# Filler products of 512 columns in five places of the start of a macaron layer, and TensorE's registers for the first tiles read earlier

## The chip, the cores and the metric

The kernel runs on one core of one Trainium2 chip. The metric is the time of one execution on the device in microseconds (us), the median of several runs. The kernel computes in 32-bit floats.

## The reference

```
x = x + 0.5 * ffn(layernorm(x))      # mixture of 8 experts, 2 picked per token
x = x + attention(layernorm(x))      # 16 heads, softmax over the queries
x = x + 0.5 * ffn(layernorm(x))

# ffn, per token: probs = softmax(flat @ Wr + br); vals, idx = top_k(probs, 2)
# out = sum over the 2 experts of w_e * (gelu(flat @ W1[e] + b1[e]) @ W2[e] + b2[e])
```

x is [2, 1024, 128]: 2048 tokens of 128 numbers. An expert's middle layer has 512 columns. Only the first feed-forward part, and of it mainly the routing, lies where the change is made.

## The kernel before, in words

The tokens of each batch half form a set: sets 0 and 1 in the first feed-forward part, 2 and 3 in the last. A set has 1024 tokens, 8 groups of 128. For each set the kernel finds the two experts of every token, sorts the 2048 picks by expert into 23 tiles of 128 rows (`TILES`), and works through the tiles; both sets of a part make a stage of 46 tiles. What follows names the engines by their programs: PE (`tensor_program`), ACT (`scalar_program`), DVE (`vector_program`), POOL (`pool_program`), SP (`sync_program`). There is no scheduler: each engine executes its own written order, and they meet at semaphores.

**Start, set 0.** SP loads the tokens, the constants with the identity (`s_id`), the router's weights (`s_wr`). DVE takes the statistics, POOL the inverse root (L1258, L1260), DVE scales (L914). PE transposes two groups of four tiles (`forward`, L466), ACT copies them out (L728), PE computes the router's logits in 8 products of 8 columns (`logits`, L473; each is two records in the trace, as for all such 32-bit products), DVE picks the experts in 13 small operations (`route_pick`, L940 to L965). PE then counts the picks with nine products (`rank`, L479 and L481), DVE copies the counts (`rank_copy`, L970) and places the picks (`route_place`, L978 to L996), which gives each token its two rows (`spos`, `r_pos`) and each of the 23 tiles its expert (`ste`, `r_te`). Between picking and the copy of the counts DVE scales set 1 (L914). Before it picks at all, DVE also waits for POOL's patterns and numbers (`s_pat`, `s_ids`):

```
            dve.wait_ge(s_pat, 2)
            dve.wait_ge(s_ids, 1)
            dve.wait_ge(s_id, 16)
            dve.wait_ge(s_br, 16)
            route_pick(0)
            scaled(1, 0)
            scaled(1, 1)
            rank_copy(0)
            route_place(0)
```

`numbers` is the last of what POOL does ahead of the sends: its copies into `xa` (L1252) follow the inverse roots of both sets.

**Sends.** POOL scatters the tokens into `slots` by 16 indirect transfers a set (`send`, L1284), set 0 and then set 1, back to back. After the 14th of set 0 it releases `s_near` (L1334). Behind the 32 sends its queue holds the scatters of the stage's results, one a tile (`scatter`, L1292).

**The first quad.** SP loads four tiles at a time, a quad, from `slots` once all 16 sends of the set have landed (`load_quad`, L330). PE transposes a quad (`turn`, L499), ACT copies it (`turned_quad`, L750) and copies each tile's expert weights (`weights`, L767).

**The stage.** Per tile PE computes four hidden products (`hidden`, L516), DVE adds the bias (L1066), ACT applies the gelu (L775), PE computes four output products (`output`, L529), DVE adds the second bias (L1079), POOL scatters. PE's order is hidden(J), every fourth time the turn of the next quad, output(J - 2). The results have a ring of 16, the quads one of 10. From tile 28 on, DVE also adds the results of set 0 to the tokens (L1029), for which SP loads the picked rows (`load_picked`) once all 23 of its scatters have landed. `output` needs the tile's expert as a number in a register: PE reads 23 of them in `hidden` when a set begins (J % TILES == 0), after the wait for `r_te`. For set 0 this is behind `turn(0)` in PE's program.

**The filler.** `warm_up` (L644) makes products that nothing reads: the matrix of ones as weights, 128 columns of `below`, into PSUM bank 3. It stands behind the second rank and behind the wait for `s_near`; `WARM = 20` of them.

The order of PE's first part is written out by hand: forward(0), logits(0), rank(0), forward(1), logits(1), rank(1), the filler, stage(0). Everything behind the first stage (attention, second stage) is untouched.

Of the kernel before, what the change touches and what calls it, by code (L numbers as in the profile page):

```python
# [4 lines left out]
F32 = mybir.dt.float32  # L5
# [6 lines left out]
P = 128  # L12
# [6 lines left out]
E, M = 8, 512  # L19
# [20 lines left out]
TILES = 2 * HT + E - 1  # L40
# [8 lines left out]
WITHIN = "a tile's expert is a count of E - 1 comparisons"  # L49
# [4 lines left out]
LOGITS, PICKED, RANKED, PLACED, SENT = 2, 3, 5, 6, 4  # L54


WARM = 20

BASE = 16512

# [1 line left out]
def macaron_kernel(nc, x, cst, wqk, wv, wo, wr, br, w1, b1, w2, b2, out):  # L62
    ctx = ExitStack()
    with ctx:
        def sem(name):
            return ctx.enter_context(nc.semaphore(name))
# [3 lines left out]
        def bank(b, n=1):  # L70
            return ps[:, b * 512:(b + n) * 512]
# [27 lines left out]
        ones = z.put("ones", [P, P], F32R)  # L99
        below = z.put("below", [P, P], F32R)  # L100
# [21 lines left out]
        ste = z.put("ste", [P, 2, QT * QUADS], I32)  # L122
# [105 lines left out]
        r_sel, r_rank, r_rk, r_pos, r_te = (sem(n) for n in ("r_sel", "r_rank", "r_rk", "r_pos", "r_te"))  # L228
# [23 lines left out]
        def tile_of(J):  # L252

            s, j = divmod(J, TILES)
            q, tt = divmod(j, QT)
            return s, s * QUADS + q, tt

        def quad_size(Q):
            return min(QT, TILES - Q % QUADS * QT)
# [12 lines left out]
        def logit_cols(s):  # L272
            return bank((7, 6, 4, 7)[s])[:, 0:HT * E]

        def rank_cols(s):
            return bank((7, 6, 5, 7)[s])[:, HT * E:(2 * HT + 1) * E]

        def forward_bank(s, g):
            return ((4, 5), (0, 1), (4, 5), (7, 7))[s][g]
# [182 lines left out]
        def tensor_program(pe):  # L462
            def forward(s, g):
                pe.wait_ge(r_xn, 2 * s + g + 1)
                for t in range(TPG):
                    last = nc.tensor.transpose(bank(forward_bank(s, g))[:, t * P:(t + 1) * P],  # L466
                                               xa[s][:, 0, g * TPG + t, 0:D], ident)
                last.then_inc(r_fwd, 1)

            def logits(s):  # L470
                pe.wait_ge(r_xf, 2 * s + 2)
                for t in range(HT):
                    last = nc.tensor.matmul(logit_cols(s)[:, t * E:(t + 1) * E], xf2[:, t, :], wr_sb[:, :],  # L473
                                            start=True, stop=True)
                last.then_inc(r_logit, 1)

            def rank(s):
                pe.wait_ge(r_sel, s + 1)
                nc.tensor.matmul(rank_cols(s), below[:, :], sel[:, s % 2, :], start=True, stop=False)  # L479
                for j in range(1, HT + 1):  # L480
                    last = nc.tensor.matmul(rank_cols(s)[:, j * E:], ones[:, :], sel[:, s % 2, 0:(HT + 1 - j) * E],  # L481
                                            start=False, stop=(j == HT))
                last.then_inc(r_rank, 1)
# [6 lines left out]

            expert = {}

            def turn(Q):
                f = Q // (2 * QUADS)
                pe.wait_ge(s_xs[Q % XRING], 16 * (Q // XRING + 1))
                if Q:
                    pe.wait_ge(s_xT, Q)
                for tt in range(quad_size(Q)):
                    last = nc.tensor.transpose(bank(4)[:, tt * P:(tt + 1) * P], xs[f][:, Q % XRING, tt, 0:D], ident)  # L499
                last.then_inc(s_xt, 1)  # L500

            def hidden(J):
                s, Q, tt = tile_of(J)
                f = s // 2
                if J % TILES == 0:
                    pe.wait_ge(r_te, s + 1)
                    _, expert[s] = nc.values_load_multi_w_load_instructions(
                        ste[0:1, s % 2, 0:TILES], engines=[mybir.EngineType.PE], min_val=0, max_val=E - 1,
                        skip_runtime_bounds_check_because=WITHIN)
                if tt == 0:  # L510
                    pe.wait_ge(s_xT, Q + 1)
                if J >= HRING:
                    pe.wait_ge(s_pre, J - HRING + 1)
                pe.wait_ge(s_wt, J + 1)
                for mc in range(MC):
                    last = nc.tensor.matmul(bank(J % HRING)[:, mc * P:(mc + 1) * P],  # L516
                                            wt[f][:, J % WRING, mc * P:(mc + 1) * P],
                                            xT[f][:, Q % 2, tt * P:(tt + 1) * P], start=True, stop=True)
                last.then_inc(s_h, 1)

            def output(J):
                s = J // TILES
                f = s // 2
                pe.wait_ge(s_gel, J + 1)
                if J >= 2:
                    pe.wait_ge(s_ysb, J - 1)
                e = expert[s][J % TILES]
                for mc in range(MC):
                    last = nc.tensor.matmul(y_cols(J), gel[f][:, J % HRING, mc * P:(mc + 1) * P],  # L529
                                            e2[f][:, bass.ds(e * (MC * D) + mc * D, D)],  # L530
                                            start=(mc == 0), stop=(mc == MC - 1))
                last.then_inc(s_y, 1)

            def beside(J):
                f, j = divmod(J, STAGE)
                if f == 0:
                    for g in range(2):
                        if j == NORMED + 5 + 2 * g:
                            if g:
                                pe.wait_ge(n_lo, 1)  # L540
                            turned(0, g)
                else:
                    for g in range(2):
                        if j == g:
                            pe.wait_ge((r_res, r_xf)[g], (4, 2 * 3 + 1)[g])
                            forward(3, g)
                    if j == LOGITS:
                        logits(3)
                    if j == RANKED:
                        rank(3)  # L550

            def stage(f):
                first = f * STAGE
                if f == 0:
                    turn(0)
                for J in range(first, first + STAGE + 2):
                    if J < first + STAGE:
                        s, Q, tt = tile_of(J)
                        hidden(J)
                        if tt == 1 and Q + 1 < 2 * (f + 1) * QUADS:  # L560
                            turn(Q + 1)
                        beside(J)
                    if J == first + 2:
                        pe.wait_ge(s_e2[f], 16)
                    if J >= first + 2:
                        output(J - 2)
# [71 lines left out]
                                                start=(p == 0), stop=(p == NP - 1))  # L638
                last.then_inc(r_back, 1)

            def warm_up(n, w):

                for _ in range(n):
                    nc.tensor.matmul(bank(3)[:, 0:w.shape[1]], ones[:, :], w, start=True, stop=True)  # L644


            pe.wait_ge(s_id, 16)
            forward(0, 0)
            forward(0, 1)
            pe.wait_ge(s_wr, 16)  # L650
            logits(0)
            pe.wait_ge(s_pat, 2)
            pe.wait_ge(s_ids, 1)
            rank(0)
# [1 line left out]
            forward(1, 1)  # L656
            logits(1)
            rank(1)
            pe.wait_ge(s_near, 1)
            warm_up(WARM, below[:, :])  # L660
            stage(0)


# [566 lines left out]

        def pool_program(pool):
            def patterns():
                nc.gpsimd.memset(ones[:, :].bitcast(F32), 1.0)
                nc.gpsimd.memset(blank[:, :], 0.0).then_inc(s_pat, 1)
                nc.gpsimd.iota(home[:, :, :], [[N, 2], [P, HT]], base=0, channel_multiplier=1)
                nc.gpsimd.iota(steps_i[:, :], [[1, QT * QUADS]], base=0, channel_multiplier=0)
                nc.gpsimd.iota(full_i[:, :], [[P, HT]], base=0, channel_multiplier=0).then_inc(s_iota, 1)
                pool.wait_ge(s_pat, 1)
                nc.gpsimd.memset(blank[:, D:D + 1].bitcast(I32), BLANK)
                pool.wait_ge(s_zero, 1)  # L1240
                nc.gpsimd.memset(blanks[:, :].rearrange("p (j r) -> p j r", r=ROW)[:, :, D].bitcast(I32), BLANK)
                nc.gpsimd.affine_select(below[:, :], ones[:, :], [[1, P]], ALU.is_gt, 0.0, base=0,
                                        channel_multiplier=-1).then_inc(s_pat, 1)
# [117 lines left out]
            for j in range(SENT, STAGE):  # L1361
                scatter(STAGE + j)

        s_zero, s_near = sem("s_zero"), sem("s_near")
        r_gate, s_gated, s_iota = sem("r_gate"), sem("s_gated"), sem("s_iota")
        SUM_STEP, SEND_STEP = 6, 10

# [18 lines left out]
        @block.tensor  # L1386
        def _(pe):
            tensor_program(pe)
# [38 lines left out]
```

## Time and profile before

| | us |
|---|---|
| median of 3 runs | 671.6 |
| lowest, highest | 670.13, 672.28 |
| the profiled execution's own time | 671.36 |
| its span | 669.6 |

The profile is one execution by the hardware profiler, in microseconds from the start of its span. A row of the timeline has the start, the time from the first start to the last end, the engine, the line of the kernel, what is written from what, the shape and the number of instructions, and in brackets how long the engine was idle before and what released it. A row of the chain has a start, the time until the chain's next piece, and what ran or was waited for; "issue" is time for which the profile shows no cause. In the stretches the granted clock is TensorE's, 1.00 being 2.4 GHz and 0.50 being 1.2 GHz. The time of an execution is a little longer than its span (here by 1.8 us).

### The profile page before, as it was taken

How to read it: one execution, taken by the hardware profiler on the slowest of the kernel's cores; microseconds unless marked ns; L12 is line 12 of the kernel's file. 1: busy time of each engine (PE TensorE's matmuls, PEld its weight loads, DVE VectorE, ACT ScalarE, POOL GpSimd, SP SyncE). 2: the span in 40 equal slices, each digit the busy share in tenths (PEclk: the TensorE clock that was granted, in tenths of full speed). 3: DMA queues.
4: the chain of work that ended last, by engine and by line, in shares of the span. 5: the costliest groups of instructions: out<-in, count | busy, mean ns of one | idle time of the engine just before them, and what ended most of it. 6: DMA issues, size and time to landing. Idle time of an engine off the chain costs nothing.

```text
span 669.6 us, 12064 instructions
## 1 busy us (share of the span) xinstructions
PE 607.4 (91%) x3668; PEld 366.2 (55%) x3668; DVE 500.2 (75%) x1187; ACT 474.6 (71%) x804; POOL 245.3 (37%) x370
## 2 busy tenths in 40 slices
PE   3539999998999999999999899999999997999990
PEld 2539999985233332333497223333333386999990
DVE  6523646767899999999746899999999923754563
ACT  3306766655899999999523789999999923666661
POOL 4477645640165311111240015531111111477761
PEclk9999999999899999999999899999999998999996
DMA  7835403038971111010018512112110060013423
GB/s 227 334 99 177 124 27 87 31 109 282 185 125 63 64 64 47 18 64 0 1 45 282 209 64 87 55 49 65 63 64 1 24 194 2 31 50 106 126 69 95
DMA packets 53073, 63.68 MB, mean 95 GB/s; under 512 B 6749, under 2 KB 37862, under 8 KB 52756
## 3 DMA queue, kind: packets, MB, share of 16 engines
q1 hardware_dynamic: 48020, 54.47, 27.5%
q0 software_dynamic: 4992, 8.45, 3.9%
q8 instruction: 32, 0.52, 0.3%
q14 instruction: 29, 0.24, 0.1%
HBM read 38.94 MB, written 25.77 MB: 97 GB/s over the span
## 4 chain that ended last, share of the span: by engine, by line
PE 82%; DVE 6%; DMA 4%; issue 4%; POOL 2%; ACT 1%; SPq 1%; ACTq 0%; DVEq 0%; POOLq 0%
PE ps L617 35%; PE ps L605 12%; PE ps L529 11%; PE ps L516 11%; PE ps L636 4%; PE ps L473 2%; DVE ef L1133 1%; PE ps L499 1%; DMA yl<-picked 1%; DMA ks<-qk_parts 1%; POOL slots L1284 1%; PE ps L481 1%; PE ps L590 1%; DMA picked<-ysb,xs 1%; POOL picked L1292 1%
## 5 line engine op out<-in xcount | busy, mean ns | idle before, releaser
L1133 DVE TENSOR_SCALAR_CACHE_REDUCE ef<-ps 128x1024 f32<-128x1024 f32 x256 | 306.9, 1214 | 11.5 <-PE ps L605 5.9
L824 ACT ACTIVATE ef<-ef,nmax 128x1024 f32<-128x1024 f32 x256 | 293.9, 1148 | 14.8 <-DVE ef L1133 8.6
L617 PE MATMUL ps<-ef,vs 128*64 128x512 f32 x1024 | 251.2, 612 | 0.2
L1317 POOL TENSOR_TENSOR vs<-V,rsum 128x128 f32<-128x128 f32 x128 | 51.1, 400 | 274.8 <-DVE rsum L1139 274.8
L617 PEld LDWEIGHTS ps<-ef,vs 128*64 128x64 f32 x1024 | 63.6, 137 | 122.8 <-issue 109.3
L1292 POOL DMA_INDIRECT picked<-ysb,xs x92 | 90.3, 982 | 65.1 <-DVE ysb L1079 49.9
L1066 DVE TENSOR_TENSOR pre<-ps,bias 128x512 f32<-128x512 f32 x92 | 63.3, 689 | 58.0 <-PE ps L516 50.0
L605 PE MATMUL ps<-qs,ks 64*128 64x512 f32 x512 | 99.5, 449 | 6.3 <-DVE ef L1133 4.6
L775 ACT ACTIVATE gel<-pre 128x512 f32<-128x512 f32 x92 | 57.8, 628 | 63.8 <-DVE pre L1066 62.8
L516 PE MATMUL ps<-xT,wt 128*128 128x128 f32 x736 | 100.4, 281 | 2.2 <-ACT wt L767 1.8
L605 PEld LDWEIGHTS ps<-qs,ks 64*128 64x128 f32 x512 | 40.4, 186 | 111.7 <-DVE ef L1133 104.9
L529 PE MATMUL ps<-e,gel 128*128 x736 | 97.9, 277 | 0.5 <-ACT gel L775 0.5
L516 PEld LDWEIGHTS ps<-xT,wt 128*128 128x128 f32 x736 | 92.6, 198 | 3.0 <-ACT xT L750 1.8
L529 PEld LDWEIGHTS ps<-e,gel 128*128 128x128 f32 x736 | 90.2, 193 | 0.7 <-issue 0.7
L1284 POOL DMA_INDIRECT slots<-xa,spos x64 | 63.3, 990 | 30.6 <-issue 26.0
L767 ACT ACTIVATE wt<-e 128x512 f32 x92 | 56.5, 616 | 4.0 <-issue 4.0
L1079 DVE TENSOR_TENSOR ysb<-ps,b2bc 128x128 f32<-128x128 f32 x92 | 26.6, 290 | 30.4 <-PE ps L529 30.4
L824 ACT ACTIVATION_READ_ACCUMULATOR ef<-ef,nmax 128x1 f32 x256 | 47.7, 186 | 0.0
L750 ACT ACTIVATE xT<-ps 128x512 f32<-128x512 f32 (+1 forms) x24 | 13.7, 572 | 26.9 <-PE ps L499 26.5
L636 PE MATMUL ps<-wo_sb,oT 128*128 128x128 f32 x256 | 29.4, 276 | 1.6 <-ACT oT L829 1.6
L636 PEld LDWEIGHTS ps<-wo_sb,oT 128*128 128x128 f32 x256 | 28.9, 192 | 3.3 <-issue 3.3
L1139 DVE RECIPROCAL rsum<-esum 128x2 f32<-128x2 f32 x128 | 20.5, 160 | 2.6 <-ACT ef L824 2.5
(112 smaller groups left out, 395.3 us busy)
## 6 DMA issues: line engine op xcount, KB each, us to landing
e<-in_w SPq DMA_DIRECT2D x4, 2048.0 KB, 8.5
qs<-qk_parts SPq DMA_DIRECT2D x32, 256.0 KB
ks<-qk_parts SPq DMA_DIRECT2D x32, 256.0 KB
xs<-slots SPq DMA_DIRECT2D x20, 258.0 KB, 4.8
yl<-picked SPq DMA_DIRECT2D x16, 256.0 KB, 3.9
qk_parts<-sthi SPq DMA_DIRECT2D x16, 256.0 KB, 3.6
qk_parts<-stlo SPq DMA_DIRECT2D x16, 256.0 KB, 4.2
slots<-blanks SPq DMA_DIRECT2D x2, 1483.5 KB, 11.1
```

The source lines that it names most:

```text
L516: last = nc.tensor.matmul(bank(J % HRING)[:, mc * P:(mc + 1) * P], wt[f][:, J % WRING, mc * P:(mc + 1) * P], xT[f][:, Q % 2, tt * P:(tt + ...
L529: last = nc.tensor.matmul(y_cols(J), gel[f][:, J % HRING, mc * P:(mc + 1) * P], e2[f][:, bass.ds(e * (MC * D) + mc * D, D)], start=(mc == ...
L605: last = nc.tensor.matmul(bank(slot_bank(u) + half), ks[rows, k % 2, m * P:(m + 1) * P], qs[rows, k % 2, half * 512:(half + 1) * 512], sta ...
L617: last = nc.tensor.matmul(bank(6 + half)[x * VD:(x + 1) * VD, :], vs[:, t % VRING, x * VD:(x + 1) * VD], ef[:, (2 * t + x) % ERING, half * ...
L636: last = nc.tensor.matmul(bank(outproj_bank(b, g))[:, tt * D:(tt + 1) * D], oT[:, p, j * P:(j + 1) * P], wo_sb[:, p, :], start=(p == 0), s ...
L767: nc.scalar.activation(wt[f][:, J % WRING, :], e1[f][:, bass.ds(expert[s][J % TILES] * M, M)], ACT.Copy).then_inc(s_wt, 1)
L775: nc.scalar.activation(gel[f][:, J % HRING, :], pre[f][:, J % 2, :], ACT.Gelu).then_inc(s_gel, 1)
L824: nc.scalar.activation(ef[:, c, :], ef[:, c, :], ACT.Exp, scale=-1.0, bias=nmax[:, c:c + 1], accum_out=esum[:, c:c + 1]).then_inc(s_exp, 1)
L1066: nc.vector.tensor_tensor(pre[f][:, J % 2, :].rearrange("p (c t) -> p c t", c=MC), bank(J % HRING).rearrange("p (c t) -> p c t", c=MC), bi ...
L1133: nc.vector.tensor_scalar(ef[:, c, :], bank(slot_bank(u), 2), -1.0, None, ALU.mult, ALU.min, accum_out=nmax[:, c:c + 1]).then_inc(s_max, 1)
L1284: nc.gpsimd.indirect_dma_start(slots[s], bass.IndirectOffsetOnAxis(spos[:, s % 2, k, t:t + 1], 0), xa[s][:, k, t, 0:ROW], None, bounds_che ...
L1292: nc.gpsimd.indirect_dma_start(picked[s], bass.IndirectOffsetOnAxis(xs[f][:, Q % XRING, tt, D:D + 1].bitcast(I32), 0), ysb[f][:, J % YRING ...
```

## The change

Filler products become 512 columns wide (the ones, read four times over), and stand in five places instead of one: 14 ahead of the wait for the identity, as soon as POOL has written the ones; 2 between the first transposes and the wait for the router's weights; 12 behind the logits of set 0; 18 where the 20 stood; 3 behind the turn of the first quad. PE reads the registers of set 0 behind the second rank, ahead of the wait for `s_near`. A semaphore `s_ones` is added.

```diff
-WARM = 20
+WARM = (14, 2, 12, 18, 3)
...
+            def load_experts(s):
+                pe.wait_ge(r_te, s + 1)
+                _, expert[s] = nc.values_load_multi_w_load_instructions(
+                    ste[0:1, s % 2, 0:TILES], engines=[mybir.EngineType.PE], min_val=0, max_val=E - 1,
+                    skip_runtime_bounds_check_because=WITHIN)
...
             def hidden(J):
                 s, Q, tt = tile_of(J)
                 f = s // 2
-                if J % TILES == 0:
-                    pe.wait_ge(r_te, s + 1)
-                    _, expert[s] = nc.values_load_multi_w_load_instructions(
-                        ste[0:1, s % 2, 0:TILES], engines=[mybir.EngineType.PE], min_val=0, max_val=E - 1,
-                        skip_runtime_bounds_check_because=WITHIN)
+                if J % TILES == 0 and s:
+                    load_experts(s)
...
                 if f == 0:
                     turn(0)
+                    warm_up(WARM[4])
...
-            def warm_up(n, w):
+            def warm_up(n):
 
                 for _ in range(n):
-                    nc.tensor.matmul(bank(3)[:, 0:w.shape[1]], ones[:, :], w, start=True, stop=True)
-
-
+                    nc.tensor.matmul(bank(3).rearrange("p (a b) -> p a b", b=P), ones[:, :],
+                                     ones[:, :].unsqueeze(1).broadcast_to([P, 4, P]), start=True, stop=True)
+
+
+            pe.wait_ge(s_ones, 1)
+            warm_up(WARM[0])
             pe.wait_ge(s_id, 16)
             forward(0, 0)
             forward(0, 1)
+            warm_up(WARM[1])
             pe.wait_ge(s_wr, 16)
             logits(0)
+            warm_up(WARM[2])
             pe.wait_ge(s_pat, 2)
             pe.wait_ge(s_ids, 1)
             rank(0)
...
             rank(1)
+            load_experts(0)
             pe.wait_ge(s_near, 1)
-            warm_up(WARM, below[:, :])
+            warm_up(WARM[3])
             stage(0)
...
-                nc.gpsimd.memset(ones[:, :].bitcast(F32), 1.0)
+                nc.gpsimd.memset(ones[:, :].bitcast(F32), 1.0).then_inc(s_ones, 1)
```

## Rows read from the trace of the kernel before

**Rows 1.** The page, its first line.

```profile
span 669.6 us, 12064 instructions
```

**Rows 2.** The chain that ended last, 41 to 64 us: start, us, what.

```profile
45.09 3.57 DMA xs<-slots
...
48.70 1.13 PE ps L499 x4
...
51.23 3.75 PE ps L516 x16
...
55.83 1.37 PE ps L516 x8
57.20 0.89 PE ps L529 x8
...
62.56 0.44 PE ps L499 x4
```

**Rows 3.** Timeline of PE, 0 to 50 us: start, us, group, idle time before it.

```profile
7.98 1.09 PE L466 MATMUL ps<-consts,xa 128*128 128x128 f32 x4 [7.98 <-DVE xa L914]
9.24 1.11 PE L466 MATMUL ps<-consts,xa 128*128 128x128 f32 x4 [0.17 <-DVE xa L914]
11.13 3.56 PE L473 MATMUL ps<-wr_sb,xf 128*128 128x8 f32 x16 [0.78 <-ACT xf L728]
18.28 0.40 PE L479 MATMUL ps<-sel,below 128*128 128x72 f32 x1 [3.60 <-DVE sel L965]
...
41.33 4.53 PE L644 MATMUL ps<-below,ones 128*128 128x128 f32 x20 [9.41 <-POOL warm L1334]
```

**Rows 4.** Timeline of PE, 365 to 570 us: work of the first 30 us, met again.

```profile
365.95 1.03 PE L481 MATMUL ps<-sel,ones 128*128 128x64 f32 x8
...
559.04 0.63 PE L466 MATMUL ps<-consts,xa 128*128 128x128 f32 x4 [1.78 <-DVE xa L914]
...
563.33 1.95 PE L473 MATMUL ps<-wr_sb,xf 128*128 128x8 f32 x16 [2.77 <-ACT xf L728]
```

**Rows 5.** Busy time of PE, PEld, DVE, ACT, POOL, then PE's granted clock, in stretches.

```profile
41.00:46.00 5.00, 4.53 (x20) 4.34 (x20) 0.00 (x0) 0.00 (x0) 3.90 (x6) 1.00 0.17 53
165.00:173.00 8.00, 7.17 (x20) 2.29 (x22) 5.49 (x13) 6.10 (x12) 0.80 (x2) 0.57 0.66 205
565.00:569.00 4.00, 4.00 (x23) 4.00 (x23) 0.37 (x2) 0.87 (x2) 0.70 (x1) 0.57 0.00 0
```

**Rows 6.** Timeline of DVE, 14 to 22 us.

```profile
14.82 0.23 DVE L940 TENSOR_TENSOR spr<-ps,br_sb 128x64 f32<-128x64 f32 x1 [3.27 <-PE ps L473]
...
18.05 2.14 DVE L914 TENSOR_SCALAR xa<-xt,mv,rstd 128x128 f32<-128x128 f32 x8
20.37 0.23 DVE L970 COPY srk<-ps 128x72 f32<-128x72 f32 x1 [0.18 <-PE ps L481]
```

**Rows 7.** Timeline of POOL, 0 to 103 us.

```profile
0.82 0.20 POOL L1233 MEMSET ones<- 128x128 f32 x1
...
13.69 0.20 POOL L1252 COPY xa<-home 128x16 int32<-128x16 int32 x1
23.20 1.24 POOL L1284 DMA_INDIRECT slots<-xa,spos  x1 [9.31 <-issue]
...
64.47 0.97 POOL L1292 DMA_INDIRECT picked<-ysb,xs  x1 [0.30 <-DVE ysb L1079]
...
78.04 1.20 POOL L1292 DMA_INDIRECT picked<-ysb,xs  x1 [0.82 <-DVE ysb L1079]
...
101.58 0.97 POOL L1292 DMA_INDIRECT picked<-ysb,xs  x1 [0.53 <-issue]
```

**Rows 8.** Timeline of ACT, 49 to 51 us.

```profile
49.85 0.60 ACT L750 ACTIVATE xT<-ps 128x512 f32<-128x512 f32 x1 [18.73 <-PE ps L499]
```

**Rows 9.** The chain again, 163 to 180 us: products of 512 columns.

```profile
167.54 3.61 PE ps L617 x8
...
175.07 1.87 PE ps L617 x8
```

More of the change, by code:

```diff
@@ L1362, in pool_program @@
                 scatter(STAGE + j)
-        s_zero, s_near = sem("s_zero"), sem("s_near")
+        s_zero, s_near, s_ones = sem("s_zero"), sem("s_near"), sem("s_ones")
         r_gate, s_gated, s_iota = sem("r_gate"), sem("s_gated"), sem("s_iota")
```

## The prediction

> **What bounds the kernel now.** I read the page first: a span of 669.6 us [rows 1], with PE busy in nearly all of its slices behind the first few. The change touches nothing behind the first stage, so I ask where PE stands still or runs slowly before it, and whether what is won there reaches the end. The chain of waits from 41 us on has PE in nearly every piece of the first stage, so a start that comes earlier ought to be passed on. Ahead of it stand the load of the first tiles (3.57 us), the turn of the first quad (1.13 us), a gap up to 51.23, and hidden products of 3.75 us for 16 records where later 8 take 0.89 us [rows 2]. The timeline of PE for 0 to 50 us shows what comes before: short bursts with waits between them, and 20 filler products that end at 45.86, 2.84 us ahead of the turn [rows 3].
>
> Second reading: the same work, early and late, in the timeline of PE. Eight logits products (16 records) take 3.56 us at 11.13 and 1.95 us at 563.33; a quad of transposes 1.11 us at 9.24 and 0.63 us at 559.04, each after an idle stretch [rows 3, 4]. The granted clock falls in two stretches of a few microseconds [rows 5], where products of 512 columns go from 1.87 us for eight to 3.61 us [rows 9]: the two levels, 2.4 and 1.2 GHz. By durations PE runs at the lower one from its first instruction until inside the group at 55.83 (1.37 us, between 1.78 and 0.89 [rows 2]), that is until about 56.8. The granted clock of that time reads 1.00 all the same [rows 5], so reading and durations disagree, and I go by the durations. On such readings the Trainium skill (TensorE: Matmul & The Clock Gate, Seeing it yourself) says that the recorded clock events have been seen to be unreliable and are to be cross-checked. By the row as it stands nothing early could get faster, and the sum would be the register term alone; this is a rival below.
>
> **What lifts the clock.** It rose again after about 6.9 us at the lower level in one stretch (a mean of 0.57 over 8 us: 2 x 0.43 x 8) and 3.4 us in another (0.57 over 4 us), both with PE almost wholly busy [rows 5]. It did not rise in the 20 products of 128 columns (4.53 us), nor in the logits products of 8 columns [rows 3]. The new fillers have 512 columns. At the lower level one costs 3.61 / 8 = 0.451 us, at the upper 1.87 / 8 = 0.234 us [rows 9].
>
> **The change, part by part.**
> Fourteen products ahead of the first tokens. They wait for the ones, written at 1.02 [rows 7]; from about 1.1 us they take 14 x 0.451 = 6.3 us at most and end by 7.4, before the first transposes at 7.98 [rows 3]. Cover: 0.5 us. Cost 0. The clock is up by then, I take it.
>
> Two products ahead of the logits: 0.47 us in a wait of 0.78 us [rows 3]; at the lower level 0.90 us, 0.1 too much.
>
> First tokens to the first picks. The second group of transposes starts at 9.24 behind DVE and shrinks from 1.11 to 0.63; with 0.7 us for ScalarE's copy the logits run from 10.6 to 12.55 instead of ending at 14.69 [rows 3, 4]. That is 2.1 us early, but not all is kept: the picks also wait for POOL's numbers, whose last copy ends at 13.89 [rows 7] and hangs on no PE work. So DVE starts at 13.93 rather than 14.82 [rows 6]: 0.89 us. What is late next is POOL.
>
> Twelve products ahead of the rank sums: at the upper level 2.8 us, from 12.55 to 15.4, where the picks come at 18.28 - 0.89 = 17.4 [rows 3]. At the lower level 5.4 us, to 18.0: 0.6 late. The rank sums themselves took 2.1 us until the copy at 20.37; at the upper level about 1.1 (eight of nine records are 1.03 us [rows 4]). But DVE meanwhile scales the second half, 18.05 + 2.14 = 20.19 [rows 6], moved to 19.30, so only 0.15 us more is won. First term: 0.89 + 0.15 = **1.0 us** to the first send at 23.20 [rows 7], and through the sends, which go at their own pace, to the load at 45.09. The second set's transposes, logits and rank get faster too; its sends queue behind the first's, and I count 0.
>
> Registers of the first set. They are read where PE waits anyway. Before, the copied quad was ready at 49.85 + 0.60 = 50.45 [rows 8] and the first hidden product began at 51.23 [rows 2]. Of these 0.78 us, 0.1 is hand-over: **0.68 us**. The read's own microsecond or so now stands behind the second rank, in the wait of 9.41 us [rows 3].
>
> Eighteen products ahead of the first quad. The filler's release moves with the sends, so the distance to the turn stays 48.70 - 41.33 = 7.37 us. All at the lower level: 18 x 0.451 = 8.1 us, 0.75 late. With the clock up after 3.4 to 6.9 us they take 5.8 to 7.5 us: in time. Then the turn costs 0.63 for 1.11: **0.48 us**.
>
> Three products between turn and copy: 0.70 us beside a copy that takes 0.60 with hand-overs on both sides [rows 8]. Cost 0 to 0.05; at the lower level 1.35, 0.7 late.
>
> On transposes one rule speaks against the change: the Trainium skill (TensorE: Matmul & The Clock Gate, Part 4: PE-mode transpose) says that the full clock does not engage for transpose-mode products. By that rule the 0.48 us would be 0. The trace disagrees: a turn among busy products takes 0.44 us [rows 2].
>
> Start of the first stage. From first hidden to first output product: 57.20 - 51.23 = 5.97 us [rows 2]. At the upper level: three tiles of 0.89, one turn of 0.44 and 0.2 for a start from standing, 3.3 us; ScalarE and DVE follow at that pace, as they do from 57 us on. Here this is 2.67 us. But the clock rose 5.6 us into this group, and it can rise after 3.4 [rows 5]: then 15 records at 0.223 and 13 at 0.111 make 4.8 us, 1.5 won. Between 1.5 and 2.67, I take **2.1 us** for the typical execution.
>
> Sum: 1.0 + 0.68 + 0.48 + 2.1 = 4.3 us, against the profiled execution's own 671.36 us: 667.1. The median of the runs is 671.6, 0.2 above; I say 667.0.
>
> Is it passed on? POOL moves by 1.0 us only, PE by 4.3, so POOL begins its scatters 3.3 us more behind. It had caught up with DVE at 78.04, at its eleventh scatter [rows 7]; it runs at 1.28 us a scatter (0.97 and 0.30 idle [rows 7]), PE at some 1.9 a tile (two groups of 0.89 and a quarter of a turn [rows 2]), so it now catches up five or six tiles later, at about the 17th. The first that is waited for with no slack is the 23rd, at 101.58 [rows 7], for the picked rows; the ring of 16 results has slack as the first scatter lands long before the 17th result. Cost 0.
>
> **Rivals.**
> 1. The clock falls again between the first fillers and the ranks, as PE then has little but transposes and 8-column products. For: the trace has no such stretch at the upper level. With logits at the lower level, 10.6 + 3.57 = 14.2, then 12 x 0.451 to 19.6, then rank of 2.06 to 21.65: 1.3 us later than 20.37 instead of 1.0 earlier. 667.1 + 2.3 = 669.4. Chance 0.14.
> 2. The doubled durations are not the clock (the granted clock reads 1.00). Only the registers count: 671.36 - 0.7 = 670.7. Against: it is twofold record by record (3.56 / 16 = 0.223 us, 0.89 / 8 = 0.111), and it ends inside a group. 0.07.
> 3. POOL, moved by 1.0 only, or the picked rows hold the stage: up to 3.3 us are given back, 670.4. Against: the working above. 0.06.
> 4. Slower: fillers of 512 columns with these gaps never lift the clock, and the twelve stand ahead of the rank sums. Logits 11.25 to 14.8, fillers to 20.2, rank to 22.3: 1.95 us late. The eighteen end 0.6 us after the quad is there. With the register gain lost behind the three products, 671.36 + 2.5 = 673.9. It decides once PE is at the lower level at both places. Against: the rises of [rows 5] with PE full. 0.05.
>
> **How the numbers follow.** My forecast has 0.68, a faster start by 3.5 to 5 us. A measurement of this kernel can tell about 0.3%, 2.0 us, from no change. Below 669.6 lie nearly all of the forecast, half of rival 1 and some of rival 3: 0.79. Within 0.3%: rival 2, the rest of 1 and 3: 0.16. Slower: 0.05. The range goes from 665.2 (all terms at their upper ends, and 1.3 us for the spread of the runs) to 669.5, which takes in rival 1.
>
> **What would show it.** Right: first logits in 2.0 us, not 3.6; picks released by POOL at about 13.9; first send near 22.2; turn in 0.6 us at about 47.7; first hidden product 1.3 us after the turn's start, 16 records in 1.9 us; first output product near 52.4 (57.20 less 4.8, with this execution's own start). Wrong: first send at or behind 23.2, a turn of 1.1 us, rank sums that start when the fillers end, or DVE waiting for picked rows near 105 us by microseconds.

## The result, and the profile after

Seven runs of the changed kernel have a median of 666.89 us (664.82 to 669.33), against 671.6 (669.19 to 673.77) before: a ratio of 0.9929, 95% interval 0.9910 to 0.9948. That is 4.7 us faster; 667.0 was forecast. The profiled execution took 668.36 us, its span 666.6, so it is one of the longer ones. Why the spans of the two profiles differ by 3.0 us only (669.6 and 666.6) is told with experiments 5 and 6.

The timeline of PE after, 0 to 49 us, in the columns of [rows 3]:

```profile
1.08 5.17 PE L648 MATMUL ps<-ones 128*128 128x512 f32 x14 [1.08 <-POOL ones L1243]
...
9.23 0.66 PE L466 MATMUL ps<-consts,xa 128*128 128x128 f32 x4 [0.62 <-DVE xa L924]
...
10.66 2.73 PE L473 MATMUL ps<-wr_sb,xf 128*128 128x8 f32 x16 [0.31 <-ACT xf L738]
13.25 5.38 PE L648 MATMUL ps<-ones 128*128 128x512 f32 x12
18.47 0.20 PE L479 MATMUL ps<-sel,below 128*128 128x72 f32 x1
...
40.47 6.79 PE L648 MATMUL ps<-ones 128*128 128x512 f32 x18 [10.69 <-POOL warm L1344]
48.05 0.66 PE L505 MATMUL ps<-consts,xs 128*128 128x128 f32 x4 [0.79 <-DMA xs<-slots]
```

Fourteen wide fillers take 5.17 us, less than the 6.3 us of the lower level, so the clock rose among them, and end at 6.25, far from the transposes at 7.97. The second group of these takes 0.66 us where it took 1.11 [rows 3]. The logits take 2.73, between the 3.56 of before and the 1.95 of the upper level [rows 4]: the clock fell inside them. The twelve fillers then ran low, 5.38 us, and the rank sums had to wait for them until 18.47. Turn and late fillers stand as forecast. The busy table says the same (columns as in [rows 5]; the last but two is the granted clock):

```profile
8.00:11.00 3.00, 2.06 (x14) 1.43 (x14) 2.91 (x16) 1.68 (x4) 0.49 (x3) 1.00 0.93 315
12.00:18.00 6.00, 6.00 (x18) 5.03 (x19) 3.63 (x17) 0.26 (x1) 1.79 (x10) 0.50 0.88 288
...
46.00:50.00 4.00, 3.21 (x18) 2.20 (x17) 0.00 (x0) 1.11 (x2) 3.09 (x4) 1.00 1.06 292
```

1.00 up to 11 us, 0.50 from 12 to 18, 1.00 again from 46. The readings are not to be trusted from zero, though. Before, 1.00 stood over 20 fillers of 128 columns in 4.53 us [rows 5]. In experiment 3, behind a rise and a fall of the clock, the same 20 fillers take the same 4.53 us, and there the granted clock reads 0.50. So 1.00 is right only once the fillers have lifted the clock, and 0.50 appears with the first fall.

DVE after, 12 to 24 us:

```profile
13.96 0.23 DVE L950 TENSOR_TENSOR spr<-ps,br_sb 128x64 f32<-128x64 f32 x1 [2.43 <-POOL xa L1262]
...
19.57 0.23 DVE L980 COPY srk<-ps 128x72 f32<-128x72 f32 x1 [0.25 <-PE ps L481]
```

The picks begin at 13.96 and wait for POOL's copy into `xa`, no longer for the logits, as forecast. The counts are copied at 19.57 instead of 20.37 [rows 6]. POOL after, 0 to 103 us:

```profile
22.39 1.24 POOL L1294 DMA_INDIRECT slots<-xa,spos  x1 [8.52 <-issue]
...
83.32 0.97 POOL L1302 DMA_INDIRECT picked<-ysb,xs  x1 [0.84 <-DVE ysb L1089]
...
97.25 0.97 POOL L1302 DMA_INDIRECT picked<-ysb,xs  x1 [0.63 <-issue]
```

First send 22.39, 0.81 earlier [rows 7]. Behind the 32 sends the scatters run back to back to the 15th; the 16th, at 83.32, is the first with 0.84 of idle time. The 23rd, on which the picked rows hang, comes 4.33 us earlier than in [rows 7]. The chain after, 47 to 60 us:

```profile
48.05 0.66 PE ps L505 x4
48.70 0.70 PE ps L648 x3
49.41 2.04 PE ps L519 x16
...
52.78 0.89 PE ps L532 x8
```

First hidden product 1.36 us behind the turn's start (2.53 before), first output product at 52.78 (57.20 before [rows 2]): 4.42 us ahead. And the lead is passed on. PE begins the attention part at 138.93, where it began at 143.27 (before, then after):

```profile
143.27 0.48 PE L577 MATMUL ps<-xhi,wqklo 128*128 128x512 f32 x1 [0.54 <-issue]
```

```profile
138.93 0.47 PE L581 MATMUL ps<-xhi,wqklo 128*128 128x512 f32 x1 [0.54 <-issue]
```

### The profile page after: what moved, and what is told of

It reads as the page before. It is cut to its first block, busy times and chain, and to the rows that moved or that the text cites. A ratio compares the mean times of both kernels' runs of the same rounds, so it can differ in the third digit from the quotient of the medians.

```text
span 666.6 us, 12122 instructions
## 1 busy us (share of the span) xinstructions
PE 616.4 (92%) x3697; PEld 372.1 (56%) x3697; DVE 500.5 (75%) x1187; ACT 474.3 (71%) x804; POOL 244.6 (37%) x370
## 4 chain that ended last, share of the span: by engine, by line
PE 83%; DVE 6%; DMA 4%; issue 3%; POOL 2%; ACT 1%; SPq 0%; DVEq 0%; POOLq 0%; ACTq 0%
PE ps L621 35%; PE ps L609 13%; PE ps L532 12%; PE ps L519 11%; PE ps L640 4%; PE ps L473 2%; DVE ef L1143 1%; PE ps L505 1%; POOL slots L1294 1%; DMA xs<-slots 1%; PE ps L648 1%; PE ps L594 1%; DMA ks<-qk_parts 1%; DMA slots<-xa,spos 1%; PE ps L481 1%
## 5 line engine op out<-in xcount | busy, mean ns | idle before, releaser
L519 PE MATMUL ps<-xT,wt 128*128 128x128 f32 x736 | 98.7, 278 | 1.0 <-ACT wt L777 0.9
L519 PEld LDWEIGHTS ps<-xT,wt 128*128 128x128 f32 x736 | 90.8, 195 | 1.9 <-issue 1.5
L648 PE MATMUL ps<-ones 128*128 128x512 f32 x49 | 19.0, 558 | 11.8 <-POOL warm L1344 10.7
```

## The experiments

Executions of the same kernel differ by 2.5 to 8 us from the lowest to the highest, so I read each part from its place in the profile and take the times as a check. Ratios are to the kernel before on the same chip, and brackets behind them are 95% intervals.

**1. Registers alone.** Fillers as before.

```diff
-WARM = (14, 2, 12, 18, 3)
+WARM = (0, 0, 0, 20, 0)
...
-            warm_up(WARM[3])
+            for _ in range(WARM[3]):
+                nc.tensor.matmul(bank(3)[:, 0:P], ones[:, :], below[:, :], start=True, stop=True)
```

> Only the registers move; the filler is the old one (20 products of 128 columns) and the four new fillers are gone. My theory: first send stays near 23.2 us, the turn of the first quad stays at 1.1 us, the first hidden product comes about 1.85 us after the turn's start instead of 2.53 (0.68 won), the stage still starts at the lower clock level (16 hidden records in about 3.7 us). Time 0.7 us below before, too little to be told from it in a timing. Rival (the doubled durations are not the clock, so that the registers are all of the gain): the whole 4.7 us of the change would stand here.

670.23 us against 671.33; 0.9982 (0.9962 to 1.0001). Its chain:

```profile
48.80 1.13 PE ps L505 x4
...
50.60 3.79 PE ps L519 x16
...
56.09 0.89 PE ps L532 x8
```

From turn to first hidden product 1.80 us instead of 2.53: 0.73 won. The turn still takes 1.13. The rival that this is all of the gain falls.

**2. Late fillers and registers, nothing early.**

```diff
-WARM = (14, 2, 12, 18, 3)
+WARM = (0, 0, 0, 18, 3)
```

> The registers, the 18 wide products ahead of the first quad and the 3 behind its turn; no filler in the first 30 us. My theory: first send near 23.2 us as before, logits 3.56 us; turn in 0.66 us, 16 hidden records in about 2.0 us, first output product 3.4 us after the first hidden one. 3.3 us below before (0.68 + 0.48 + 2.1), so 0.8 to 1.0 above the change. Rival (the fillers of the first 15 us are needed for the clock of the stage): the turn and the first hidden products run at the lower level.

667.69 us against 671.33; 0.9935 (0.9913 to 0.9958). Its chain:

```profile
48.65 0.66 PE ps L505 x4
49.31 0.70 PE ps L648 x3
50.01 2.04 PE ps L519 x16
...
53.38 0.89 PE ps L532 x8
```

A turn of 0.66 us, 16 hidden records in 2.04, first output product 3.37 us behind the first hidden one (5.97 before, 5.49 in experiment 1). It is at 53.38, 3.82 us ahead of before. Most of the change is here, and the early fillers are not needed for it.

**3. Early fillers alone.** Registers and late filler as before.

```diff
-WARM = (14, 2, 12, 18, 3)
+WARM = (14, 2, 12, 20, 0)
...
-            load_experts(0)
...
-                if J % TILES == 0 and s:
+                if J % TILES == 0:
...
-            warm_up(WARM[3])
+            for _ in range(WARM[3]):
+                nc.tensor.matmul(bank(3)[:, 0:P], ones[:, :], below[:, :], start=True, stop=True)
```

> Only the 14, 2 and 12 wide products; registers read at the old place, old filler of 20 products of 128 columns. My theory: first send at 22.2 to 22.5 us, 0.8 to 1.0 earlier, held by POOL's numbers and not by the logits; turn 1.1 us; stage as slow at its start as before. Time 0.8 to 1.0 us below before. Rival (the early fillers are worth as much as the halved logits, 1.6 to 2.1 us, and more through the second set): send at 21 to 21.5 us and 2 us below before.

670.72 us against 671.33; 0.9981 (0.9966 to 0.9997). The turn comes 0.8 us earlier, and is slow again. PE and DVE:

```profile
10.67 1.92 PE L473 MATMUL ps<-wr_sb,xf 128*128 128x8 f32 x16 [0.31 <-ACT xf L738]
12.45 2.99 PE L648 MATMUL ps<-ones 128*128 128x512 f32 x12
...
40.06 4.53 PE L670 MATMUL ps<-below,ones 128*128 128x128 f32 x20 [9.67 <-POOL warm L1344]
```

```profile
13.97 0.22 DVE L950 TENSOR_TENSOR spr<-ps,br_sb 128x64 f32<-128x64 f32 x1 [2.43 <-POOL xa L1262]
...
19.25 0.23 DVE L980 COPY srk<-ps 128x72 f32<-128x72 f32 x1
```

In this execution the clock stayed up through the logits (1.92 us), the fillers ended at 15.4, and the copy of the counts waited for nothing but DVE's own scaling: 19.25, the first send at 22.07, 1.13 us earlier than in [rows 7]. The logits ended 2.1 us early and the picks began 0.85 early, so POOL's numbers hold the rest. Of the 1.13 us only 0.79 reach the turn (47.91 against 48.70), as the load of the first tiles took 4.06 us here and 3.57 before. The old fillers, at 40.06, are those of the reading of 0.50 above.

**4. The fillers made narrow.** Twice as many of 128 columns.

```diff
-WARM = (14, 2, 12, 18, 3)
+WARM = (28, 4, 24, 36, 6)
...
-                    nc.tensor.matmul(bank(3).rearrange("p (a b) -> p a b", b=P), ones[:, :],
-                                     ones[:, :].unsqueeze(1).broadcast_to([P, 4, P]), start=True, stop=True)
+                    nc.tensor.matmul(bank(3)[:, 0:P], ones[:, :], ones[:, :], start=True, stop=True)
```

> The change with every filler product cut from 512 to 128 columns and their number doubled (28, 4, 24, 36, 6), so that they last about as long at the lower level (0.226 us each: 6.3, 0.9, 5.4, 8.1, 1.4 us). My theory (the clock rises for the wide products, as it did not for 20 of 128 columns): PE stays at the lower level until the stage; fillers of 0.226 us each; rank sums late, about 20.2 us, and slow; copy of the counts near 22.3 us; first send near 25; turn 1.1 us and late. 2 to 2.6 us slower than before, about 674. Rival (any busy PE of that length lifts the clock, width does not matter): as the change, 667.

671.3 us against 671.33; 0.9996 (0.9968 to 1.0023). Its timeline of PE:

```profile
1.08 6.24 PE L648 MATMUL ps<-ones 128*128 128x128 f32 x28 [1.08 <-POOL ones L1242]
...
14.53 5.36 PE L648 MATMUL ps<-ones 128*128 128x128 f32 x24
19.68 0.37 PE L479 MATMUL ps<-sel,below 128*128 128x72 f32 x1
...
42.69 7.94 PE L648 MATMUL ps<-ones 128*128 128x128 f32 x36 [9.40 <-POOL warm L1343]
...
52.50 2.72 PE L519 MATMUL ps<-xT,wt 128*128 128x128 f32 x16
```

Not one group of narrow fillers lifts the clock: 28 take 6.24 us, 36 take 7.94 (0.22 each), the logits 3.56. The 24 end at 19.9 and hold the rank sums, the copy comes at 21.75 and the first send at 24.57, 1.37 us late. So far as expected. The end is not: hidden products begin at 52.50 and need 2.72 us for 16 records, not 3.7, as the clock rose some 1.5 us into them. PE starts the attention part at 142.61, 0.66 ahead of before. I had taken the stage to start as slowly as before; it starts slowly, for a shorter time. Registers (0.7) and that pay for what the narrow fillers cost. Width alone is not the whole of it either: the hidden products have 128 columns too (the last row), and the clock rose among them. What is shown is that these narrow fillers do not lift it, and that wide ones in the same places do.

Its profiled execution took 675.7 all the same, and its twelve times reach from 668.45 to 676.16, four of them within 668.4 to 669.3 and five above 673.8. Does the clock rise for narrow products in the lower ones?

**5 and 6. The narrow fillers, profiled twice more.** The same kernel.

> The narrow fillers again (28, 4, 24, 36, 6 of 128 columns), one more look, as twelve times of them lay in two groups, near 668.5 to 669.2 and near 674 to 676, and the one profile stood in the upper. Theory (width decides): every look has all fillers at 0.226 us and a time of 674 to 676. Rival (narrow products lift the clock in some executions and not in others): a look with a time near 669 has fillers of 0.11 to 0.12 us somewhere in the late group of 36, a turn in 0.65 us and 16 hidden records in 2.0 us.

> A third look at the narrow fillers, with the same expectations: a time of 674 to 676 with everything at the lower level until the stage, or a time near 669 with the clock risen inside one of the groups of fillers.

674.49 and 675.69 us; both with all fillers at 0.22 us each, as in the first profile. No profile met a time near 669, so what those have is open. But what makes the upper one slow can be read behind the change. Busy time and granted clock in 150 to 200, 360 to 400 and 530 to 580 us, for the narrow fillers, then for experiment 8 (profiled at 664.46 us):

```profile
150.00:200.00 50.00, 46.90 (x189) 19.88 (x189) 40.15 (x78) 37.63 (x64) 10.90 (x24) 0.86 0.97 207
360.00:400.00 40.00, 35.57 (x147) 15.48 (x148) 33.78 (x83) 26.68 (x46) 3.19 (x8) 0.91 0.57 197
530.00:580.00 50.00, 43.87 (x306) 35.40 (x307) 21.29 (x65) 20.98 (x38) 6.89 (x11) 0.93 0.26 76
```

```profile
150.00:200.00 50.00, 47.97 (x218) 17.98 (x218) 46.33 (x92) 44.20 (x74) 15.94 (x35) 1.00 0.97 206
360.00:400.00 40.00, 36.33 (x163) 12.26 (x162) 38.94 (x88) 34.99 (x61) 7.54 (x16) 1.00 0.38 134
530.00:580.00 50.00, 44.22 (x359) 43.45 (x360) 21.46 (x70) 20.20 (x37) 12.03 (x14) 0.93 0.20 57
```

0.86, 0.91 and 0.93 against 1.00, 1.00 and 0.93: some 28 us of lower level where the other has 7 (2 x 0.14 x 50 for the first, and so on). The two kernels are 11.2 us apart, and 3.4 us of that stand where PE starts the attention part (142.61 against 139.24). The other 7.9 come behind it, where there are no fillers and no registers moved. My estimate from the 21 us more at half speed is up to 10.5 us where PE is the limit, so the falls can account for them; no run takes the falls away. The changed kernel has its share: in its profile the logits of the last set ran low at 558, in 3.58 us where [rows 4] have 1.95. Its lead of 4.91 us at the start of the last output projection (534.38 against 539.29) shrank to 3.0 by the end.

```profile
558.42 3.58 PE L473 MATMUL ps<-wr_sb,xf 128*128 128x8 f32 x16 [2.77 <-ACT xf L738]
```

**7. POOL's numbers early.** Ahead of the inverse roots of set 1, where POOL stood idle.

```diff
             for g in range(2):
                 route_inverse(0, g)
+            numbers()
             for g in range(2):
                 route_inverse(1, g)
-            numbers()
```

> The change, with POOL's numbers moved ahead of the inverse roots of the second set, where POOL stands idle (8.0 to 10.5 us). My theory (DVE's first picks wait for them, not for the logits): the picks start when the logits end, at 12.6 to 13.4 us instead of 13.96. But the twelve fillers then stand ahead of the rank sums: with the clock low they end near 18.3 us, so the copy of the counts stays at about 19.5 us and nothing is won; if the clock stays up, 0.6 to 1.0 us is won. Rival (numbers do not matter): picks still at 13.96.

666.68 us against 672.15; 0.9913 (0.9887 to 0.9938). PE, then DVE:

```profile
10.75 3.56 PE L473 MATMUL ps<-wr_sb,xf 128*128 128x8 f32 x16
14.15 5.47 PE L648 MATMUL ps<-ones 128*128 128x512 f32 x12
```

```profile
14.44 0.22 DVE L950 TENSOR_TENSOR spr<-ps,br_sb 128x64 f32<-128x64 f32 x1 [2.90 <-PE ps L473]
...
20.76 0.23 DVE L980 COPY srk<-ps 128x72 f32<-128x72 f32 x1 [0.95 <-PE ps L481]
```

The picks now wait for the logits. But in this execution the clock fell before them (3.56 us), the twelve fillers took 5.47 us to 19.6, and the rank sums waited: copy at 20.76, first send at 23.59, where I expected a copy near 19.5 at worst. It is rival 1 of the prediction, met: here the early part costs 0.4 us against [rows 7] instead of winning 1.0.

**8. The twelve left out.** (14, 2, 0, 18, 3), numbers at the old place.

> The change without the twelve fillers behind the logits. My theory: they bring nothing, as DVE scales the second set for 2.1 us beside the rank sums and POOL's sends have their own pace: copy of the counts at 19.3 to 19.6 us, first send at 22.2 to 22.4 us, same time as the change within 0.3 us. Rival (they are needed for the rank sums): copy at 20 us or later.

665.67 us against 672.15; 0.9916 (0.9886 to 0.9946), where the change has 0.9929 and 0.9925 on its two chips. PE:

```profile
11.01 3.56 PE L473 MATMUL ps<-wr_sb,xf 128*128 128x8 f32 x16
18.16 0.40 PE L479 MATMUL ps<-sel,below 128*128 128x72 f32 x1 [3.60 <-DVE sel L975]
```

The clock fell early here too. With nothing ahead of them, the rank sums start with their picks at 18.16; copy at 20.25, outside what I expected (19.3 to 19.6, as with quick logits), and first send at 23.08. That is the sign I had given for the rival (20 or later), but the missing twelve did not bring it: the logits were slow, so that the picks began at 14.70 and DVE's scaling ended at 20.07, and the slow rank sums cost 0.2 us at most. The twelve bring nothing that these runs can show and, when the clock has fallen, stand in the way (experiment 7).

**9. Twenty-four instead of twelve.** (14, 2, 24, 18, 3).

> The change with 24 fillers behind the logits instead of 12: the price of a filler that stands ahead of released work. My theory: the first 12 last to about 18.3 us as in the change; the other 12 take 0.23 to 0.45 us each, 2.7 to 5.4 us, all of it on the path to the first send and to the end: first send at 25 to 28 us, time 2.5 to 5.5 us above the change, 669.5 to 672.5. Rival (PE's work before the sends does not set them): the same time as the change.

667.35 us against 672.15; 0.9933 (0.9911 to 0.9956). PE:

```profile
12.62 5.71 PE L648 MATMUL ps<-ones 128*128 128x512 f32 x24
```

A miss: the clock stayed up, 24 took 5.71 us and ended near 18.2, the rank sums began 0.8 us late and were quick, and DVE's scaling hid that: copy at 19.41, first send at 22.23. The price that I gave came from fillers at the lower level; none shows in this profile. Its eleven runs reach from 665.43 to 671.58, the change's seven from 664.82 to 669.33, on other chips.

**10. Numbers early, four fillers behind the logits.** (14, 2, 4, 18, 3), numbers as in 7.

> As the last, with 4 fillers behind the logits instead of 12. My theory: the picks start at 12.6 to 13.4 us and the rank sums when the picks are there, 3.4 us later; the rank sums may take 2.1 us again, but DVE scales for 2.1 us beside them. Copy of the counts at 18.2 to 19.0 us, first send 0.5 to 1.3 us ahead of the change's 22.39, the time 0.5 to 1.3 us below the change. Rival (the twelve keep the clock up for the second set and this matters): not faster than the change.

665.22 us against 672.15; 0.9906 (0.9877 to 0.9934). DVE, then POOL:

```profile
12.73 0.23 DVE L950 TENSOR_TENSOR spr<-ps,br_sb 128x64 f32<-128x64 f32 x1 [1.19 <-PE ps L473]
...
18.29 0.23 DVE L980 COPY srk<-ps 128x72 f32<-128x72 f32 x1 [0.18 <-PE ps L481]
```

```profile
21.11 1.24 POOL L1294 DMA_INDIRECT slots<-xa,spos  x1 [7.97 <-issue]
```

With quick logits the picks begin at 12.73, the counts are copied at 18.29, and the first send comes at 21.11, 2.09 us ahead of before. POOL's numbers held the picks back by 1.2 us in the change, and the first send by 0.96 (22.07 in experiment 12, where the logits are as quick). That this kernel is faster than the change the times don't show: the intervals overlap.

**11. Kept up through the logits.** As 10, with more ahead of the logits.

```diff
-WARM = (14, 2, 4, 18, 3)
+WARM = (18, 2, 4, 18, 3)
...
             forward(0, 0)
+            warm_up(2)
             forward(0, 1)
             warm_up(WARM[1])
```

> Numbers early and 4 fillers behind the logits, as before, with 18 wide fillers ahead of the first tokens instead of 14 (they end by 7.9 us) and 2 more between the two groups of transposes, in 0.6 us of waiting. My theory: the logits then run at the upper level in every execution (1.9 us, from 10.7), the picks start at 12.7 us, the counts are copied at 18.3 us and the first send comes at 21.1 us, 1.3 us ahead of the change. Time 1.3 to 1.6 us below the change; 5.5 to 6.5 below before. Rival (the clock falls all the same between the fillers and the logits): logits 2.7 to 3.6 us, send 22 to 22.5 us, time as the change.

663.76 us against 670.59; 0.9897 (0.9883 to 0.9911). PE, then POOL:

```profile
1.08 6.98 PE L648 MATMUL ps<-ones 128*128 128x512 f32 x18 [1.08 <-POOL ones L1244]
...
10.67 1.92 PE L473 MATMUL ps<-wr_sb,xf 128*128 128x8 f32 x16 [0.31 <-ACT xf L739]
```

```profile
21.11 1.24 POOL L1295 DMA_INDIRECT slots<-xa,spos  x1 [7.96 <-issue]
```

**12. The change again**, on that chip.

> The change itself, on the same chip as the last kernel: 4.3 to 4.9 us below before. First send between 22.1 us (logits at the upper level) and 23.6 us (clock fallen by 10 us, twelve fillers and rank sums late); turn 0.66 us, first output product 3.4 us behind the first hidden one whatever the early clock did.

665.23 us against 670.59; 0.9925 (0.9907 to 0.9943). PE:

```profile
10.67 1.92 PE L473 MATMUL ps<-wr_sb,xf 128*128 128x8 f32 x16 [0.31 <-ACT xf L738]
```

Logits quick, twelve fillers in 3.01 us, first send at 22.07, first output product at 52.25, 4.95 us ahead of before. Experiment 11 beats it by 1.5 us in the medians, on one chip, and its five runs lie within 2.5 us. The intervals overlap a little (0.9907 to 0.9911). Its first send is 0.96 us ahead of the change's; my theory had the clock up through the logits in every execution, and one profile with it up doesn't show that. The time is 6.8 us below before, where I had expected 5.5 to 6.5.

## Why the prediction held, and where it did not

**The sum.** Terms as forecast, as the profile of the change gives them against that of before, and as an experiment gives them alone, in us:

| term | forecast | change | where alone |
|---|---|---|---|
| start to first send | 1.0 | 0.81 | 1.13 (exp. 3) |
| registers | 0.68 | 0.70 | 0.73 (exp. 1) |
| turn | 0.48 | 0.47 | 0.47 (exp. 2) |
| start of the stage | 2.1 (1.5 to 2.67) | 2.60 | 2.12 (exp. 2 against 1) |

The column of the change adds to 4.42 at the first output product with 0.65 for the first term, which is what is left of its 0.81 at the turn: the last send took 2.56 us to land instead of 2.33. The registers' 0.70 is the time from the turn's end to the first hidden product, 1.40 before and 0.70 after. The parts timed alone won 1.1, 3.6 and 0.6 us in the medians (experiment 2 holds the registers too); 3.6 and 0.6 make 4.2, and the change won 4.7 and 5.4 on its two chips.

Two slips of the working hid in the sum. The lower end of the stage's term should be 1.2 us, not 1.5: 15 records at 0.223 and 13 at 0.111 are 4.8 us, and 5.97 less 4.8 is 1.2. With that the middle would have been 1.9, and the runs have 2.12 and 2.60, so 2.1 came close in part by luck. And 4.3 us below the median of 671.6 is 667.3, not 667.0; that the measured 666.89 lies nearer to 667.0 says nothing, as the runs spread over 4.5 us.

**What held the picks.** Right: POOL's numbers, at 13.96 against 13.93 forecast. Experiments 7 and 10 show it by removing them.

**Cover of the twelve.** Here the step failed. I took the clock to stay up from the first fillers to the rank sums. It fell inside the logits in the profile, fell before them in experiments 7 and 8, and stayed up through them in 3, 9, 10, 11 and 12. The profile even has what I had named as a sign of being wrong: the rank sums start when the fillers end, at 18.47. So fourteen and two do not hold it in every execution. With the numbers at their old place the first term is 0.8 to 1.1 us where they do, or nearly, and 0.1 in experiment 8; in experiment 7 it is -0.4. Rival 1 had this with the right mechanism and 0.14 of chance, too little as it looks: of eight profiles with wide fillers at the start, three have a clock fallen before the logits ended. Its price was too high. Where the fall came late, as in the profile, the rank sums, quick at 18.5, cost 0.2 us; where it came early, in experiment 7, the counts were copied 0.4 us late and not 1.3, as the clock was up again for most of the rank sums (eight records in 1.24 us, not 1.85).

**The two levels.** Right. Experiment 1 shows that the doubled durations are not the registers' doing, and experiment 2 that wide fillers halve them. By the granted clock as it read (1.00) they could not have been halved. The Trainium skill (TensorE: Matmul & The Clock Gate, Seeing it yourself) has such events as unreliable. The trace agrees: the reading was 1.00 from the start of the execution, which was wrong until the clock first rose. The sentence of the Trainium skill on transposes (TensorE: Matmul & The Clock Gate, Part 4: PE-mode transpose), that the full clock does not engage for them, is not borne out: 1.13 to 0.66 us for a turn.

**The slower rival** needed wide fillers that never lift the clock; in the eight profiles with wide fillers in the late place they always did. Its mechanism, fillers that stay low and hold the rank sums, showed only with the narrow ones, at a first send 1.37 us late, where I had 1.95, and even there the kernel was not slower in the median.

**Passing on.** Right: 4.42 us at 52.78, 4.34 at the attention part. POOL caught up at the 16th scatter where the 17th was forecast, and the picked rows moved with PE.

## What to carry to other kernels

Ahead of a matmul stage that starts behind a wait, count the records' durations against the same form later on, whatever the clock reading says, and fill the wait with wide products that end just before it. Fillers ahead of released work are safe only where they fit at the lower level, or where something else runs beside them: put them behind the last thing that others wait for, or take few. And before making one input of a join faster, look which other engine the join waits for; with POOL's 0.8 us of numbers moved into its idle time, and the logits quick, the picks came 1.2 us earlier than fillers alone could bring them.

## What the runs showed of the hardware

Narrow products of 128 columns, 4.5 to 7.9 us of them on end, left the clock down in every group of six profiles; products of 512 columns lifted it at the start and in the late place of every profile that has them, the first fourteen in 4.82 to 5.87 us, where all low they would take 6.3. With narrow fillers in all places (three profiles) the clock rose early in the hidden products behind them, about 1.5 us in, where the kernel before took 5.6. The hidden products are of 128 columns as well, so these runs don't give a rule by width; narrow and wide fillers differ also in number.

The same kernel, with the same input, meets falls of the clock in other places from one execution to the next: the logits of the last set took 3.58 us in the first profile of the change and 2.38 in the second, and the stretch at 150 to 200 us had a granted clock of 0.86, 0.97 and 0.86 in the three profiles of the narrow fillers. A profile of one execution can so miss the median by more than a change is worth.
